# Seventeen expert tiles between the pieces of the last batch's second half

### Which function is being tuned?

```python
def up_down(xe, guw, dw):                      # once per batch
    h = smooth_quant_linear(xe, guw)           # scales from column and row maxima, int8 product
    gate, up = jnp.split(h, 2, axis=-1)
    return smooth_quant_linear(jax.nn.silu(gate) * up, dw)

x = x + tanh(g_xattn) * vmap(up_down)(layernorm(x), fside, ctx)      # x: 4 x 512 x 512
xt = layernorm(x).reshape(2048, 512)
top_vals, top_idx = top_k(xt @ w_router, 2)    # 8 experts
w = zeros(2048, 8).at[token, top_idx].add(softmax(top_vals))
h = silu(einsum('nc,ecf->enf', xt, w1)) * einsum('nc,ecf->enf', xt, w3)
y = einsum('enc,ne->nc', einsum('enf,efc->enc', h, w2), w)
out = x + tanh(g_ffn) * y
```

### What does the change do?

The number of tiles that are certainly full after three batches, EARLY = 17, is known ahead: (3 * 2 * 512 - 8 * 127 + 127) / 128. Lists for 17 full tiles are made from the first three batches' places. These tiles run with the last batch's second half cut into pieces that stand between or within the tiles, on each engine; the other 22 tiles get their lists (late_...) once the last batch's places are known. Some buffers move: the tile loop has one PSUM bank instead of two for the transposed rows, one for the transposed middle, one for y in the early tiles, and the last batch's second half has a ring of two banks instead of three. Cut to its core:

```diff
+EARLY = ((B - 1) * 2 * T - E * (P - 1) + P - 1) // P
+LCOLS = TCOLS - EARLY
+LATE_LOOP = EARLY + 2
...
-            step(None, B - 1)
...
-        WARM = 20
+        WARM = 12
+        XT_BANK, HT_BANK, LIST_BANK = 2, 6, 5
+        def y_bank(g, s):
+            return bank[(3, 4)[s] if is_late(g) else 3]
+        L = B - 1
...  VectorE
+            def early_lists():
+                taken(dve, L - 1, ("pre", 0))
+                for k in range(2):
+                    hot_slots(k)
+                    hot_codes(k)
+                whole_tiles(te, 0.0)
+                step(nc.vector.memset(ones8, 1.0))
+                step(nc.vector.tensor_tensor_scan(incl, ones8, te, 0.0, ALU.mult, ALU.add))
+                ended_of(EARLY, te, fst)
...
+                dve.wait_ge(lists_made, 1)
+                nc.vector.tensor_copy(list_g[:, 0:EARLY], bank[HT_BANK][:, 0:EARLY]).then_inc(r_lists, 1)
...
+            def late_turns():
...
+                step(nc.vector.memset(begins[:, 0:1], 1.0))
+                step(nc.vector.tensor_tensor(begins[:, 1:LCOLS], cnt[:, 1:LCOLS], cnt[:, 0:LCOLS - 1], ALU.is_gt))
+                step(nc.vector.tensor_tensor(begins[:, 0:LCOLS - 1], begins[:, 0:LCOLS - 1], begins[:, 1:LCOLS], ALU.max))
+                turns_of_tiles(EARLY, LCOLS)
...
+            def last_batch_within(g):
+                if g == 4:
+                    b_stats(L, range(3, 4))
+                if g == 9:
+                    late_counts()
+                if g == 10:
+                    late_columns()
+            def last_batch_after(g):
+                if g == 1:
+                    b_out(L, range(0, 2))
+                if g == 2:
+                    b_out(L, range(2, 4))
+                if g == 3:
+                    b_stats(L, range(0, 3))
+                if g == 6:
+                    b_top(L)
+                if g == 7:
+                    b_weights(L)
+                if g == 8:
+                    b_ranks(L)
+                if g == 9:
+                    hot_slots(0)
+                    hot_codes(0)
...
+                if g == 12:
+                    late_lists()
+                if g == 13:
+                    late_turns()
+                    pads_kept()
+                if g == 14:
+                    pads_coded()
+                    pads_ranked()
+                if g == 15:
+                    pads_placed(range(4))
+                if g == 16:
+                    pads_listed()
             def tile(g, q):
                 hT_tile(g, q % 2)
+                if isinstance(g, int):
+                    last_batch_within(g)
                 if exists(g + 2):
                     x_to_sbuf(g + 2, (q + 2) % AHEAD)
                 if exists(g + 1):
                     h_tile(g + 1, (q + 1) % 2)
+                if isinstance(g, int):
+                    last_batch_after(g)
+            early_lists()
+            b_max(L)
+            early_turns()
+            b_s(L)
+            dve.wait_ge(r_tables, 1)
             x_to_sbuf(0, 0)
+            b_scale(L)
             x_to_sbuf(1, 1)
             h_tile(0, 0)
+            quantize(L, ab, aiv, asc_done, aq_done)
+            b_dscale(L)
             tiles(dve, tile)
...  GpSimd
             def gather(g, q_):
+                if g == EARLY:
+                    pool.wait_ge(r_lists, 2)
+                    pool.wait_ge(blank_st, 16)
+                    pool.wait_ge(rows_st, 1 + 16 * B)
+                    pool.wait_ge(x1_st, 16 * B)
...  TensorE
+            def last_batch_after(g):
+                if g == 0:
+                    turned(L, "aq", ab, CF, aq_done)
+                    turned(L, "dq", d_in, CF, dq_done)
+                    spread(L, ("ds", 0), dsc, D // P)
+                    for c in range(CF):
+                        taken(pe, L, ("aq", c))
+                        taken(pe, L, ("dq", c))
+                if g == 1:
+                    product(L, "o", aqT, dqT, CF, range(0, 2))
+                if g == 2:
+                    product(L, "o", aqT, dqT, CF, range(2, 4))
+                if g == 6:
+                    b_router(L)
...
+            turned(L, "a", ab, CF, a_done)
+            pe.wait_ge(s2_done, L * 2 + 2)
+            spread(L, ("s2", 0), s2v, CF)
+            spread(L, ("r2", 0), r2v, CF)
+            pe.wait_ge(r_tables, 1)
+            pe.wait_ge(w_lo, 3 * E)
             turn_x(0, 0)
             turn_x(1, 1)
             gate_up(0, 0)
```

More of the change, by code:

```diff
@@ L91, with place_of @@
         PLACE[u] = (base + n % ring, n // ring + 1, len(range(n % ring, len(uses), ring)))
+LAST_RING = 2
+LAST_PLACE = {}
+for n, u in enumerate(u for u in BACK if u != ("slot", 0)):
+    r = n % LAST_RING
+    LAST_PLACE[u] = (FRONT_RING + r, n // LAST_RING + 1, len(range(r, len(BACK), BACK_RING)))
+def place_of(b, use):
+    return LAST_PLACE[use] if isinstance(b, int) and b == B - 1 and use in LAST_PLACE else PLACE[use]
 def build(nc, x, guw, dww, gx, gf, wr, w1, w3, w2, cf, ch, out):
@@ L192, in build @@
         t_expert, t_wcol, t_turn = (carve([TCOLS], i32) for _ in range(3))
-        te, incl, ones8 = carve([E]), carve([E]), carve([E])
-        ended, ended_te = carve([TCOLS, E]), carve([TCOLS, E])
-        cnt, fst, tmp_t, begins, spare = (carve([TCOLS]) for _ in range(5))
+        te, incl, upto, done_e, ones8, left_e, jump = (carve([E]) for _ in range(7))
+        ended, ended_te = carve([LCOLS, E]), carve([LCOLS, E])
+        cnt, fst, tmp_t, begins, spare = (carve([LCOLS]) for _ in range(5))
+        assert at[0] <= front_words
         ident = consts[:, C_ID:C_ID + P]
@@ L326, in tiles, with is_late @@
         def tiles(eng, body):
-            for g in range(2):
+            for g in range(LATE_LOOP):
                 body(g, g % AHEAD)
-            with eng.Fori(0, (TILES - 4) // AHEAD) as turn:
-                for k in range(2, AHEAD + 2):
+            with eng.Fori(0, (TILES - LATE_LOOP) // AHEAD - 1) as turn:
+                for k in range(LATE_LOOP, LATE_LOOP + AHEAD):
                     body(turn * AHEAD + k, k % AHEAD)
-            for g in range(2 + (TILES - 4) // AHEAD * AHEAD, TILES):
+            for g in range(TILES - AHEAD, TILES):
                 body(g, g % AHEAD)
+        def is_late(g):
+            return not isinstance(g, int) or g >= EARLY
         def exists(g):
@@ L452, in s_and_inverse, with statistics @@
                 nc.vector.reciprocal(inv, v).then_inc(done, 1)
-            def statistics(b, src, st, ag, vs, nm, scale, st_done, ag_done, cell, per_tile=None):
-                for i in range(NT):
+            def statistics(b, src, st, ag, vs, nm, scale, st_done, ag_done, cell, per_tile=None, which=range(NT)):
+                for i in which:
                     if first(b) and per_tile is None:
@@ L461, in statistics @@
                     nc.vector.bn_stats(st[:, i, :], src[:, i, :]).then_inc(st_done, 1)
+                if NT - 1 not in which:
+                    return
                 dve.wait_ge(st_done, b * NT + NT)
@@ L668, in b_place, with b_ranks, step, after @@
                                         ALU.mult, ALU.mult).then_inc(r_w, 1)
+            def b_ranks(b):
+                n = place_steps
+                def step(ins):
+                    n[0] += 1
+                    ins.then_inc(r_place, 1)
+                def after():
+                    dve.wait_ge(r_place, b * PLACES + n[0])
                 ps = full(dve, b, ("pre", 0))
@@ L760, in _ @@
             rows_of_batches(dve, step_rows)
[L761 to L768, removed]
+            tiles1 = consts[:, C_G1:C_G1 + TCOLS]
+            n_steps = [0]
             def step(ins):
-                n[0] += 1
+                n_steps[0] += 1
                 ins.then_inc(t_step, 1)
-                dve.wait_ge(t_step, n[0])
-            step(nc.vector.tensor_scalar(te, taken_n[:, :], 1.0 / P, (P - 1.0) / P - 127.5 / 256, ALU.mult, ALU.add))
@@ L777, in _ @@
[L777 to L792, removed]
@@ L801, in _ @@
[L801 to L805, removed]
-            def pads_kept():
[L809 to L816, removed]
+                dve.wait_ge(t_step, n_steps[0])
@@ new lines, in late_columns, with late_table @@
+            def late_columns():
+                ended_of(LCOLS, jump, fst)
+                step(nc.vector.tensor_tensor(tmp_t, tmp_t, fst, ALU.add))
+                nc.vector.tensor_scalar(sel16, tmp_t, done_e[:, 0:1], consts[:, C_P1:C_P1 + 1], ALU.add,
+                                        ALU.is_equal).then_inc(r_codes, 1)
+            def late_table():
+                dve.wait_ge(slots_made, 2)
+                nc.vector.tensor_tensor(table16, bank[LIST_BANK][:, 0:P], slot_sum[:, :], ALU.add).then_inc(r_codes, 1)
@@ L850, in pads_placed @@
-            def pads_placed():
-                for n in range(4):
+            def pads_placed(which):
+                for n in which:
                     nc.vector.tensor_tensor(pad_slot[:, n * NT:(n + 1) * NT, :], iota.unsqueeze(1).to_broadcast([P, NT, P]),
```

(164 more changed lines are left out.)

243 lines of the change are left out of this document (155 added, 88 removed).

### What did one profiled run look like?

How to read it: one execution, slowest core, us unless ns; L and a number is a source line. 1 busy time by engine, 2 the same in 40 slices (tenths; PEclk the granted TensorE clock), 3 DMA queues, 4 the chain that set the end, 5 groups by cost and what they waited for, 6 DMA issues and landing times.

```text
span 445.4 us, 7620 instructions
## 1 busy us (share of the span) xinstructions
PE 334.1 (75%) x2070; PEld 215.4 (48%) x2079; DVE 269.1 (60%) x787; ACT 211.2 (47%) x352; POOL 254.1 (57%) x226
## 2 busy tenths in 40 slices
PE   0538746874777857846346899999999999999960
PEld 0426635663546744633245455555555454555520
DVE  3694999869987999576658543443434334344420
ACT  2876778955997879813320023233322322323220
POOL 1593579578687887762443135566474646464430
PEclk9957676959598758966665999999999999999995
DMA  8757424558157413420213227567675757575651
GB/s 269 231 171 246 150 93 143 189 188 278 39 165 284 173 57 107 177 98 0 95 63 91 67 49 117 94 128 121 115 142 97 131 109 119 96 123 97 115 72 24
DMA packets 33248, 57.10 MB, mean 128 GB/s; under 512 B 2956, under 2 KB 13452, under 8 KB 33228
## 3 DMA queue, kind: packets, MB, share of 16 engines
q0 software_dynamic: 8736, 20.77, 26.5%
q1 hardware_dynamic: 24492, 36.09, 24.2%
HBM read 38.11 MB, written 18.75 MB: 128 GB/s over the span
## 4 chain that ended last, share of the span: by engine, by line
PE 20%; issue 11%; DMA 11%; DVE 6%; POOL 4%; POOLq 1%; DVEq 0%
DMA out<-arena 11%; PE bank L1310 5%; PE bank L1316 5%; PE bank L1311 5%; POOL arena L1140 2%; PE bank L1294 2%; PE bank L1304 2%; POOL out L1158 1%; DVE arena L568 1%; POOLq L1154 1%; PE bank L1339 1%; DVE arena L853 1%; PE bank L1189 0%; DVE arena L560 0%; PE bank L1179 0%
## 5 line engine op out<-in xcount | busy, mean ns | idle before, releaser
L1158 POOL DMA_INDIRECT out<-arena x39 | 61.8, 1584 | 77.3 <-DMA out<-arena 42.0
L1189 PE MATMUL bank<-consts,arena 128*128 128x128 f32 x384 | 75.2, 362 | 35.1 <-ACT arena L932 13.8
L1189 PEld LDWEIGHTS bank<-consts,arena 128*128 128x128 f32 x384 | 62.3, 187 | 47.0 <-issue 31.3
L1016 ACT ACTIVATE arena<-bank 128x256 f32<-128x256 f32 x39 | 14.9, 383 | 101.1 <-PE bank L1316 101.1
L1310 PE MATMUL bank<-w,arena 128*128 x156 | 59.2, 380 | 2.6 <-issue 1.3
L1311 PE MATMUL bank<-w,arena 128*128 x156 | 59.1, 379 | 0.0
L1140 POOL DMA_INDIRECT arena<-rows,arena x39 | 39.5, 1012 | 25.1 <-issue 10.7
L864 DVE COPY arena<-bank 128x512 int32<-128x512 int32 x39 | 27.0, 691 | 34.0 <-PE bank L1304 33.9
L878 DVE COPY arena<-bank 128x256 int32<-128x256 int32 x39 | 16.5, 424 | 49.8 <-PE bank L1339 49.8
L1316 PE MATMUL bank<-w,arena 128*128 x156 | 40.0, 379 | 0.0
L926 ACT ACTIVATE arena<-bank,consts 128x512 bf16<-128x512 f32 x48 | 30.9, 687 | 15.2 <-PE bank L1189 15.1
(11 more groups left out here) (167 smaller groups left out, 677.3 us busy)
## 6 DMA issues: line engine op xcount, KB each, us to landing
arena<-in_L_ffn_w SPq DMA_DIRECT2D x24, 512.0 KB, 4.4
arena<-in_x SPq DMA_DIRECT2D x7, 1024.0 KB, 5.7
rows<-arena SPq DMA_DIRECT2D x4, 1056.0 KB, 4.2
arena<-in_fside_BxS2xS SPq DMA_DIRECT2D x4, 1024.0 KB, 6.3
out<-arena SPq DMA_DIRECT2D x4, 1024.0 KB, 6.3
arena<-in_ctx SPq DMA_DIRECT2D x4, 512.0 KB, 3.4
arena<-in_x SPq DMA_DIRECT2D x4, 256.0 KB, 3.6
arena<-rows,arena POOLq DMA_INDIRECT x39, 4.3
```

Source lines behind the costliest of these rows:

```text
L1158: pool.indirect_dma_start(out_rows, bass.IndirectOffsetOnAxis(list_s[:, g:g + 1], 0), yo[s], None, compute_op=ALU.add).then_inc(scattered[ ...
L1189: ins = nc.tensor.transpose(ps[:, i * P:(i + 1) * P], src[:, i, c * P:(c + 1) * P], ident)
```

### How long did it take before?

| | |
|---|---|
| time, 3 runs: median (lowest, highest) | 447.05 us (441.54, 449.14) |
| profiled execution: time, span of the trace | 447.34 us, 445.4 us |
| TensorE busy with matmuls, granted clock | 334.1 us (75%), 0.846 |
| VectorE, ScalarE, GpSimd busy | 269.1, 211.2, 254.1 us |
| DMA | 57.10 MB, mean 128 GB/s |
| chain that ended last | PE 20%, issue 11%, DMA 11%, DVE 6%, POOL 4% |

### Did it help?

The kernel now needs 0.88% more time.

| | before | changed |
|---|---|---|
| time, 20 runs each: median (lowest, highest) | 444.25 us (441.54, 450.46) | 447.97 us (445.61, 451.97) |
| ratio to before (95% interval) | | 1.0088 (1.0055 to 1.0121) |
| profiled execution: time, span | 447.34, 445.4 us | 447.39, 445.6 us |
| TensorE, VectorE, ScalarE, GpSimd busy | 334.1, 269.1, 211.2, 254.1 us | 332.1, 270.4, 212.3, 255.6 us |

The kernel is 0.9% slower, where 436 us was forecast. The profiled execution of before is one of its slower ones, so the two spans are equal. It explains why the large gain is missing, not the 3.7 us between the two medians.

A forecast was written before the change was run, and what follows sets the result against it. TensorE was taken as the limit in the tile loop, and a VectorE, ScalarE and GpSimd chain ahead of it. Sum: 447 - 34 + 13 + 4 + 6 = 436 us, range 425 to 448 us.

The forecast's parts named there:

- The earlier start: Ahead of the tile loop: lists there near 201 us, first expert matmul from 249 to about 215 us, 34 us off.
- TensorE's work for the pieces: Early tiles: router products, transposes and other pieces of the last batch's second half now take TensorE time, 13 us.
- The waits between the pieces: Early tiles: in-order waits between pieces, above all the quantized transposes after the first tile, 4 us more.
- The serial scatters of the late tiles: Late tiles: some twelve scatters follow one another at 5.5 us against TensorE's 4.6; 11 us, about 5 hidden, 6 added.
- The slower way out: Copies of nearly all 17 early tiles delayed, 20 us; no scatter delay hidden, 5 us more; 461 us; slower given 0.09.

### Why was the prediction wrong?

The main cause of the outcome: the change took 39 us off the start and gave 39 us back, 26.6 us in the 17 early tiles (the last batch's pieces between them, and the waits that these bring) and 12.7 us in the 22 late ones (scatters that wait for one another). The forecast had 34 us off and 23 us back. Point by point:

- **The earlier start** was forecast as 34 us, from the lists' own chain and the work that now lies between the lists and the first expert matmul. Right in kind: y, the result of a tile's second product, came 39.0 us earlier for the first tile (219.2 instead of 258.3 us). The lists took 6.8 us where 7.6 was forecast, and from there the first expert matmul came after 11.3 us where 14 was forecast. The stage ahead of the lists, which the change does not touch, ended 4 us earlier than in the old kernel's trace; it did so in another execution of the old kernel too, without an earlier start of the experts, so how much of the gain it makes is open.
- **TensorE's work for the pieces** was forecast as 13 us: 11.7 us measured. Right, and the forecast's own terms (3.8 us of router products and 2 us of transposes, and as much again) make 11.6 rather than 13.
- **The waits between the pieces** were forecast as 4 us, and this step failed: they were 14.9 us, in idle time of TensorE (9.9 us) and in tile matmuls that ran longer (5.0 us), mostly at half clock. The forecast looked at one place, the quantized transposes after the first tile, where TensorE waited 2.7 us. It had no term for the small VectorE steps that count the late tiles: the first of them, 8 elements in each partition, lasted 3.17 us beside GpSimd's subtractions, and TensorE waited 4.3 us behind them. It also took the router at full clock; in the middle of its 32 products the granted clock fell to 0.50 without any idle time, and the first products of the next tile ran at it. With the router in two halves the clock stayed at 1.00 there, the two steps around it took 13.1 us instead of 16.6, and the kernel took 444.2 us instead of 448.0; with those small steps moved behind the copy of the next tile's rows one wait of 4.3 us became two of 1.9 and 1.8, the clock did not fall behind them, and the kernel took 444.1 us.
- **The serial scatters of the late tiles** (a scatter that waits until the one ahead has landed) were forecast as twelve in a row that cost 11 us, of which 5 are hidden: 6 us. The mechanism was right and the size was not: 12.7 us in the changed kernel's trace, and 9.7 and 10.2 us in the two runs that left the late part as it was. The pace was nearly as forecast (5.7 us a scatter, forecast 5.5, against 4.6 us a tile), and so was the lead, the stretch by which TensorE may run ahead of the scatters before a buffer is missing: 17 of the 22 scatters were serial, nine in the old kernel; over the first 13 late tiles, all serial, they lost 14 us against TensorE (13 times 5.66 - 4.58), and y came 7.6 us later than in the old kernel. What failed is that the tiles behind these had no term. In the old kernel free scatters (3.2 us) between the serial ones restored the lead; now it was spent when the last experts came, and their four serial scatters, the same as before, cost another 5.1 us over the last nine tiles. Two runs show that these waits, and not a lost bank or late gathers, paced the late tiles: with late scatters that wait for none (half of them into a scratch tensor) the kernel took 436.8 us and the late part 100.6 us, as before the change; with such waits put ahead of fourteen scatters of the old kernel, it took 457.9 us instead of 445.1.
- **The slower way out** that the forecast named (delays in nearly all early tiles, 20 us, and no hidden scatter time, 11 us; 461 us in all) was right in part: the scatters did cost that much (12.7 us), but the delays sat in a few tiles, not in all, with 11.6, 9.5 and 9.1 us for the worst steps and 4.6 to 5.9 for most.
- **The sum.** The two terms that were too small lack 10.9 and 6.7 us; that the outcome is 12 us from the forecast and not 18 is because the start gained 5 us and the pieces 1.3 us more than forecast.

All three remedies at once (late scatters that wait for none, the router in halves, the small steps moved) gave 428.9 us, 3% less than the old kernel and the sum of what each gave alone within the noise, so the early start itself was real. What remains in the early part of that kernel, 93.5 us against 73.3, is the pieces' work (10.6 us), 8.5 us of idle time and 1 us of longer tile matmuls; no run took those apart further. The output of this kernel lacks the additions that went to the scratch tensor, so it bounds the gain and is no kernel to use.

The waits of the scatters are needed: the Trainium skill, page "DMA: Bandwidth & Descriptors", section "Rules for kernel authors", says that an accumulating DMA reads its destination and writes it later, with nothing holding the bytes in between. No run here shows what happens without that order, since the run without waits wrote to two places.

### What carries over to other kernels?

Work that is moved from an idle stretch into a stretch that one engine fills costs its own time there, and the waits that it brings weigh as much: price small operations and clock beside what runs at the same time, not as they were in the quiet stretch. When a list that is sorted by group is cut into two lists, a group can have twice as many first and last items; if those are serialized, count them per stretch, and see what restores the lead between them. A buffer's lead hides a slow stretch only once, unless a faster stretch follows.

### What did the runs show of the hardware that was not expected?

- A VectorE tensor_scalar on 8 float32 elements per partition took 3.17 us (3.16 in the runs with the free late scatters and with the router in halves) beside GpSimd's scatter issue and two subtractions, and 0.16 us in another place; it ended 0.03 us after them.
- The granted clock fell from the 2.4 to the 1.2 GHz level while TensorE was busy without a gap, in 5.0 us of float32 products with 8 columns (3.7 us in the run where the clock fell at their end). In two pieces of 1.9 us, with float32 transposes and expert products between them, it did not fall.
- An indirect scatter of 128 rows of 2 KB that adds to device memory allows the next one that must wait for it 5.4 to 5.8 us later (thirteen in a row); without the wait GpSimd issues one each 3.2 us, with a gather in between.
